# Per-group output projections gathered into runs of eight, and a reordered end, in an eight-core attention and feed-forward kernel

## What was changed

Groups 32 to 167 are taken in 17 runs of eight. The first one's room keeps the sum; a DMA adds the first half of each of the other seven to it, one after another (semaphores `d_run`, counted by `ADDED`), and one projection is made for the run at 124 steps after the base of its last group. The other 120 groups are projected each for itself. Rooms are no longer given in a fixed cycle but by a small planner, each group getting the one that is free first. The pitch is wider in three of four stretches. At the end the last two groups are projected at 96 steps from the last base, s is loaded ahead of x, and outputs 56 to 59 go to a room of `E_b` that is free by then.

```diff
-PITCH = [(0, 24.0), (640, 21.9), (2448, 22.6), (4096, 23.3)]
+PITCH = [(0, 24.0), (640, 22.4), (2448, 23.1), (4096, 23.4)]
...
+D_LAST = 96
...
-P_0, P_1 = 26, 170
-D_PADD = 100
-D_PAIR = 120
+P_0, P_1 = 32, 168
+RUN = 8
+D_PADD = 102
+D_RUN = 124
+
+
+def in_run(t):
     return P_0 <= t < P_1
+
+
+def head(t):
+    return t - (t - P_0) % RUN if in_run(t) else t
+
+
+def tail(t):
+    return head(t) + RUN - 1 if in_run(t) else t
 
 
 def proj_step(t):
     S = base(t + 1 if BATCH and t > N_A and t % 2 == 0 else t)
-    if paired(t):
-        return base(t) + D_PAIR
+    if in_run(t):
+        return base(t) + D_RUN
+    if t >= NG - 2:
+        return base(NG - 1) + D_LAST
...
-EARLY = [0, 1, 2, 3, 4, 6]
-CYCLE = [5] + [EARLY[(N_A + i) % 6] for i in range(6)]
-ROOM = [EARLY[t % 6] if t < N_A else CYCLE[(t - N_A) % 7] for t in range(NG)]
+def rooms():
+    free, room = [0] * NROOM, []
+    for t in range(NG):
+        r = min((r for r in range(NROOM) if t >= N_A or r != 5), key=lambda r: (free[r], (r - t) % NROOM))
+        room.append(r)
+        free[r] = proj_step(tail(t)) + 6 if head(t) == t else base(t) + D_PADD + 16
+    return room
+
+
+ROOM = rooms()
...
-PROJ_AT = [t for t in range(NG) if not paired(t) or t % 2 == 1]
+PROJ_AT = [t for t in range(NG) if tail(t) == t]
...
+        late_dn = E_b[:, ROOM[NG - 7] * 4096:ROOM[NG - 7] * 4096 + 2048]
+
         def dn(n):
+            if n // 4 == 14:
+                return late_dn[:, n % 4 * TT:(n % 4 + 1) * TT]
             return (gs if n // 4 % 2 == 0 else us)[:, n % 4 * TT:(n % 4 + 1) * TT]
...
+            load_sfin(12)
+            load_sfin(13)
             load_late_x(0)
             load_late_x(1)
             load_late_x(2)
             load_late_x(3)
-            load_sfin(12)
-            load_sfin(13)
...
                     e.wait_ge(d_fst[1], 16 * (NP // 2))
+                elif n // 4 == 14:
+                    e.wait_ge(p_ctx, N_PROJ[NG - 6])
                 elif n >= 8:
                     e.wait_ge(v_fin, 2 * (n - 8) + 2)
...
-                if v is not None and paired(v) and v % 2 == 1:
-                    e.wait_ge(d_pair[ROOM[v - 1]], 16 * PAIR_IN[v])
+                if v is not None and head(v) != v:
+                    e.wait_ge(d_run[ROOM[head(v)]], 16 * ADDED[v])
                 elif v is not None:
-                    e.wait_ge(p_ctx, N_PROJ[v + 2 if paired(v) else v + 1])
+                    e.wait_ge(p_ctx, N_PROJ[tail(v) + 1])
...
-                if paired(t):
-                    room = ROOM[t - 1]
-                    e.wait_ge(d_pair[room], 16 * PAIR_IN[t])
+                if in_run(t):
+                    room = ROOM[head(t)]
+                    e.wait_ge(d_run[room], 16 * ADDED[t])
...
-            def add_pair(t):
-                a, b = ROOM[t - 1], ROOM[t]
-                e.wait_ge(d_acc[a], 16 * IN_ROOM[t - 1])
+            def add_to_head(t):
+                a, b = ROOM[head(t)], ROOM[t]
+                if head(t) == t - 1:
+                    e.wait_ge(d_acc[a], 16 * IN_ROOM[t - 1])
+                else:
+                    e.wait_ge(d_run[a], 16 * ADDED[t - 1])
                 e.wait_ge(d_acc[b], 16 * IN_ROOM[t])
                 e.dma_start(out=E_b[:, a * 4096:a * 4096 + 2048], in_=E_b[:, b * 4096:b * 4096 + 2048],
-                            accum_op=ALU.add).then_inc(d_pair[a], 16)
+                            accum_op=ALU.add).then_inc(d_run[a], 16)
```

More of the change, by code:

```diff
@@ L131 @@
 BATCH = True
-P_0, P_1 = 26, 170
-D_PADD = 100
-D_PAIR = 120
-def paired(t):
+P_0, P_1 = 32, 168
[3 more added lines that the diff above has]
+def in_run(t):
     return P_0 <= t < P_1
+def head(t):
+    return t - (t - P_0) % RUN if in_run(t) else t
+def tail(t):
+    return head(t) + RUN - 1 if in_run(t) else t
 def proj_step(t):
     S = base(t + 1 if BATCH and t > N_A and t % 2 == 0 else t)
-    if paired(t):
-        return base(t) + D_PAIR
+    if in_run(t):
+        return base(t) + D_RUN
+    if t >= NG - 2:
+        return base(NG - 1) + D_LAST
     near = any(-160 <= S - STEPS * (NU + 32 * k) <= 0 for k in range(NTT))
@@ L151 @@
 NROOM = 7
-EARLY = [0, 1, 2, 3, 4, 6]
-CYCLE = [5] + [EARLY[(N_A + i) % 6] for i in range(6)]
-ROOM = [EARLY[t % 6] if t < N_A else CYCLE[(t - N_A) % 7] for t in range(NG)]
+def rooms():
[6 more added lines that the diff above has]
+ROOM = rooms()
 BEFORE = [max([v for v in range(t) if ROOM[v] == ROOM[t]], default=None) for t in range(NG)]
 IN_ROOM = [sum(ROOM[v] == ROOM[t] for v in range(t + 1)) for t in range(NG)]
-PROJ_AT = [t for t in range(NG) if not paired(t) or t % 2 == 1]
+PROJ_AT = [t for t in range(NG) if tail(t) == t]
 N_PROJ = [sum(v < t for v in PROJ_AT) for t in range(NG + 1)]
-PAIR_IN = [sum(ROOM[v - 1] == ROOM[t - 1] for v in range(1, t + 1, 2) if paired(v)) for t in range(NG)]
+ADDED = [sum(ROOM[head(v)] == ROOM[head(t)] for v in range(t + 1) if head(v) != v) for t in range(NG)]
 NZ = 1
@@ L197 @@
 EXP_T = table(LAST, lambda t: base(t) + D_EXP, range(NG))
-PADD_T = table(LAST, lambda t: base(t) + D_PADD, [t for t in range(1, NG, 2) if paired(t)])
+ADD_T = table(LAST, lambda t: base(t) + D_PADD, [t for t in range(NG) if head(t) != t])
 SUM_T = table(LAST, lambda t: base(t) + D_SUM, range(NG))
@@ L319, in x_of @@
             return xfin[n % 4] if n < 48 else late_x[n // 4 - 12][:, n % 4 * 512:(n % 4 + 1) * 512]
+        late_dn = E_b[:, ROOM[NG - 7] * 4096:ROOM[NG - 7] * 4096 + 2048]
         def dn(n):
+            if n // 4 == 14:
+                return late_dn[:, n % 4 * TT:(n % 4 + 1) * TT]
             return (gs if n // 4 % 2 == 0 else us)[:, n % 4 * TT:(n % 4 + 1) * TT]
         def dn4(gr):
+            if gr == 14:
+                return late_dn
             return (gs if gr % 2 == 0 else us)[:, :]
@@ L351, in build_program @@
         d_acc = [sem(f"d_acc{i}") for i in range(NROOM)]
-        d_pair = [sem(f"d_pair{i}") for i in range(NROOM)]
+        d_run = [sem(f"d_run{i}") for i in range(NROOM)]
         d_fq = [sem(f"d_fq{i}") for i in range(4)]
@@ L1242, in gpsimd_engine @@
                     add_halves(t)
-                for t in PADD_T[S]:
-                    add_pair(t)
+                for t in ADD_T[S]:
+                    add_to_head(t)
         block = ctx.enter_context(nc.Block())
```

## The computation

```python
xn = layernorm(x)                                    # x: 4 x 4096 x 2048, chunks c of 64
q, k, v = split(einsum('nlck,cki->nlci', xn, Wqkv) + bqkv)
scores = einsum('nlcd,nled->nldce', q, k) / 8        # channel d: 32 x 32 over the chunks
attn = softmax(scores, axis=-1)
ctx = einsum('nldcm,nlcd->nldm', attn, v)            # a sum over the chunk c
s = einsum('nlck,ko->nlco', ctx.transpose, Wout) + bout
fuse = silu((xn @ w_gate) * s_gate) * ((xn @ w_up) * s_up)     # 2048 -> 8192
g = silu((fuse @ w_down) * s_down)                             # 8192 -> 2048
x = x + s * g
```

## Where the time went without the edit

| | before |
|---|---|
| time of three runs, us | 2944.33, 3214.43 (median), 3483.7 |
| profiled execution, us | 2947.43 |
| its span on the slowest core (others), us | 2945.9 (2928.3 to 2944.5) |
| TensorE busy | 98% |
| VectorE busy | 91% |
| ScalarE busy | 72% |
| GpSimd busy | 16% |
| granted TensorE clock | 0.997 to 0.999 |
| DMA additions inside E_b | 328, 512 KB each, 5.6 us to landing |

### Its profile

One profiled execution on the slowest core, in us unless ns is written; L12 is line 12 of the kernel. 1 busy time (PEld: TensorE's weight loads), 2 busy tenths in 40 slices (PEclk: granted clock), 3 DMA queues, 4 the chain that ended last, 5 costly groups with the idle time before them and its releaser, 6 DMA issues.

```text
span 2945.9 us, 40970 instructions; the slowest of 8 cores (2928.3 to 2945.9 us)
## 1 busy us (share of the span) xinstructions
PE 2892.9 (98%) x14528; PEld 1316.0 (45%) x14528; DVE 2671.9 (91%) x2598; ACT 2121.0 (72%) x2123; POOL 479.4 (16%) x688
## 2 busy tenths in 40 slices
PE   6999999999999999999999999999999999999998
PEld 3444444444444444444444444444444444444443
DVE  5999999999999999999999999999998899999812
ACT  6878889999899998888888888884454554455411
POOL 1111111111111111111111111112221222222210
PEclk9999999999999999999999999999999999999999
DMA  9866558777677676666666656689899799989775
GB/s 287 254 208 175 156 151 210 190 186 180 169 191 173 165 173 157 154 147 147 145 149 142 143 139 157 142 251 275 239 275 325 233 273 341 264 235 312 236 222 174
DMA packets 241879, 599.97 MB, mean 204 GB/s; under 512 B 19728, under 2 KB 109840, under 8 KB 225808
## 3 DMA queue, kind: packets, MB, share of 16 engines
q0 software_dynamic: 97952, 405.33, 53.5%
q1 hardware_dynamic: 143008, 191.92, 21.5%
q10 hardware_dynamic: 720, 0.10, 0.0%
HBM read 227.15 MB, written 83.89 MB: 106 GB/s over the span
## 4 chain that ended last, share of the span: by engine, by line
PE 86%; DMA 4%; DVE 4%; issue 3%; ACT 2%; DVEq 0%; POOL 0%; SPq 0%; ACTq 0%; POOLq 0%
PE pb L1091 28%; PE pb L1055 26%; PE pb L1057 26%; PE pb L1125 3%; DMA E_b<-E_b 2%; PE pb L1105 2%; PE pb L1048 1%; DVE E_b L880 1%; DVE bst L757 1%; DMA fin<-s_d 1%; DVE z L897 1%; ACT E_b L693 0%; DMA xn<-x_tm 0%; DVE z L906 0%; DMA E_b<-x_tm 0%
## 5 line engine op out<-in xcount | busy, mean ns | idle before, releaser
L1055 PE MATMUL pb<-xn,wring 128*128 128x512 bf16 (+1 forms) x4112 | 1556.5, 379 | 4.7 <-ACT us L658 3.6
L1057 PE MATMUL pb<-xn,wring 128*128 128x512 bf16 (+1 forms) x4112 | 1555.1, 378 | 0.0
L693 ACT ACTIVATE E_b<-E_b 128x4096 bf16<-128x4096 bf16 x256 | 924.3, 3611 | 51.7 <-DVE E_b L889 51.0
L1055 PEld LDWEIGHTS pb<-xn,wring 128*128 128x128 bf16 x4112 | 402.4, 98 | 491.0 <-issue 50.0
L1091 PE MATMUL pb<-xn,wring 128*128 128x512 bf16 x2704 | 606.7, 381 | 3.3 <-ACT gs L673 3.3
L1057 PEld LDWEIGHTS pb<-xn,wring 128*128 128x128 bf16 x4112 | 402.7, 98 | 444.0 <-issue 0.8
L880 DVE TENSOR_TENSOR E_b<-qkv 128x4096 bf16<-128x4096 bf16 x256 | 584.6, 2284 | 7.2 <-PE pb L1125 6.7
L889 DVE TENSOR_TENSOR E_b<-E_b,smax 128x4096 bf16<-128x4096 bf16 x256 | 584.5, 2283 | 0.1
L937 DVE TENSOR_TENSOR E_b<-E_b,u_b 128x4096 bf16<-128x4096 bf16 x256 | 584.5, 2283 | 0.1
L1091 PEld LDWEIGHTS pb<-xn,wring 128*128 128x128 bf16 x2704 | 261.3, 98 | 319.4 <-issue 22.0
L1212 POOL DMA_DIRECT2D E_b<-E_b x256 | 228.5, 892 | 967.1 <-DVE E_b L937 940.1
(11 more groups left out here) (75 smaller groups left out, 1718.3 us busy)
## 6 DMA issues: line engine op xcount, KB each, us to landing
E_b<-E_b POOLq DMA_DIRECT2D x328, 512.0 KB, 5.6
wring<-wgu_pk POOLq DMA_DIRECT2D x92, 1024.0 KB, 5.8
wring<-wd_pk POOLq DMA_DIRECT2D x169, 512.0 KB, 5.9
wqkv_b<-wd_pk POOLq DMA_DIRECT2D x87, 512.0 KB, 6.5
fuse_d<-gs SPq DMA_DIRECT2D x128, 256.0 KB, 5.1
xn<-fuse_d SPq DMA_DIRECT2D x16, 2048.0 KB, 14.8
qkv<-qkv_d SPq DMA_DIRECT2D x120, 256.0 KB, 7.5
qkv_d<-fin SPq DMA_DIRECT2D x48, 512.0 KB, 7.5
```

The lines of the kernel that those rows point to most:

```text
L693: e.activation(ev, ev, AF.Exp)._wait_ge(v_msub, t + 1).then_inc(a_exp, 1)
L1055: e.matmul(pb[2 * (u % 2)][:, n0:n1], wring[:, w + c * 128:w + (c + 1) * 128], rv, start=(c == 0), stop=(c == CH - 1))
L1057: o = e.matmul(pb[2 * (u % 2) + 1][:, n0:n1], wring[:, w + (CH + c) * 128:w + (CH + c + 1) * 128], rv, start=(c == 0), stop=(c == CH - 1))
```

## Expected

The prediction took TensorE to set the time, with VectorE just behind. From 2946 us it took 26 for projections and 3 for the last-output wait, and added 2 for small waits: 2919 us, range 2904 to 2942 us.

## Measured

The kernel now needs 1.1% less time.

| | before | after |
|---|---|---|
| median of the runs, us (lowest to highest) | 3214.43 (2944.33 to 3483.7) | 2911.8 (2909.72 to 3306.01) |
| ratio of the times, 95% interval | | 0.9889 [0.9865, 0.9913] |
| span of the slowest core, profiled, us | 2945.9 | 2908.9 |
| mean span of the eight cores, us | 2937.3 | 2903.6 |
| TensorE's own time in projections, us | 109.9 | 78.6 |

Some executions of every kernel here have one die at a lower granted clock (0.87 in one of 3306 us); 3214.43 us is one of those, and the ratio compares the others. The change makes the kernel 1.1% faster: 32.7 us of 2944.5, the middle of the other two times before (2944.33 and 2944.74).

What follows compares the result with a forecast made beforehand.

Steps and rivals of the forecast that it cites:

- TensorE bounds the kernel: From 300 to 1960 us TensorE is busy over 99%, VectorE 95 to 97%; only TensorE's stream or waits move the end.
- 55 lone ones gone and 8 in couples come: TensorE's stream: 184 projections become 137; 55 at 0.55 us go and 8 at 0.50 us come, 26 us less.
- their price: TensorE's time held by projections: 0.55 us for a lone one, 1.00 us for two together.
- the wider pitch makes up for the shorter steps: Pitch 22.4 for 21.9 and 23.1 for 22.6 steps: VectorE, ScalarE and additions should keep their time per group.
- TensorE's wait of 3.3 us at the last outputs: Kernel's end: wait put down to the 24.7 us load of s; claimed to go, 3 us less in the sum.
- loading s ahead of x: Order of loads at the end: with the free room, claimed to remove TensorE's 3.3 us wait for the last outputs.
- TensorE's 8.3 us of waits on additions: TensorE's waits for DMA additions: left as they are, with no term in the sum.
- the 2 us that I gave back for small new waits: Kernel's end: later last projection and x loading in the last 48 us cost 1 to 3 us, summed as 2.
- The way to no gain: Crowded last 48 us, 12 us at the tail, and room waits at 17 run starts, 17 us: time 2948 us.

## Afterwards

### Why the forecast held in its mechanism and missed in its sizes

The main cause: TensorE is the engine that sets the end, and 47 projections fewer took 31.3 us out of its stream, where the mean span fell by 33.7. That is 188 matmuls fewer, and 51 fewer changes from the 128x128 matmuls to a projection's 128x64 ones and back ("entries": 98 lone projections became 43, and 43 couples of two side by side became 47). With runs of two in place of eight and all else as changed, the first down matmul (slot 256) began at 1976.3 us, as in the kernel before (1976.6), where runs of eight have 1946.1; timed, the kernel lost 26 us of the 32.7 it had gained.

- That TensorE bounds the kernel and the chain ends on its matmuls: right; it is 98% busy before and after.
- That there would be 47 projections fewer, 55 lone ones gone and 8 in couples come: right.
- **The step that failed: their price.** I said 0.55 us of TensorE for a lone one, 1.00 for a couple and 26 us in all. The starts of the matmuls have 0.648, 1.080 and 31.3 us. I read the 0.55 off the chain of waits, which credits 0.55 to the projection and puts 0.32 us on the next gate matmul, whose turn is 0.22; those 0.10 us are the projection's too. With the 46 couples taken apart, the same 548 matmuls in 46 entries more, TensorE's time in projections rose by the 9.9 us that 46 entries of 0.216 us make, and not by the 4.6 us that my prices give.
- That the wider pitch makes up for the shorter steps and VectorE stays just behind: it did stay behind, at 97.4 to 97.8% between 1200 and 1900 us, and the pitch is worth more than the prediction says. With the old pitch VectorE was at 98.5 to 98.9% there, and the kernel took 13 us more. How it holds TensorE up is not shown: of TensorE's 5.1 us of waits in that stretch 2.0 were for VectorE and 3.1 for ScalarE.
- That TensorE's wait of 3.3 us at the last outputs goes: right, but only three of the eight cores have it (3.3, 3.3 and 2.7 us); the new end put alone into the kernel before gave a ratio of 0.9993 [0.9981, 1.0005]. That loading s ahead of x has a part in it was wrong: with x first again the time stayed at 0.9881 of before. By the code it is the free room that frees TensorE, as outputs 56 to 59 no longer wait for one that needs the last s; the room was not taken back by itself.
- That TensorE's 8.3 us of waits on additions stay, a term put at nothing: wrong; 3.1 us were left on the slowest core, and they came back (9.1 us) with the old pitch. Against the 2 us that I gave back for small new waits stand 5.7 us of them, so 5.2 us less of the one and 3.7 us more of the other largely cancel: luck, not part of the reasoning.
- The way to no gain (a crowded end, waits for rooms at each run's start) did not come: the first load of s was in use 49 us before the end, and VectorE waited 3.9 us for rooms in all, 6.7 before.

The sum was 2919 us, 27 below the profiled span of 2946; the kernel takes 2911.8, and the ratio makes the gain 32.7 us. The base was left unsaid: I counted from the profiled execution and did not say that the median before is 3214.43 us. Counted from that median the same 2919 us is a gain of 9%, which is not what happened; 2944.33 us, a time before that fits the profile, stood beside it.

### What to carry to other kernels

On a bound TensorE, price a small matmul by the time from the last start before it to the first start behind it, less one ordinary gap; the piece that a chain of waits gives it leaves out what it does to its neighbour. Linear work that can be summed before the matrix product belongs on an engine or DMA with room, and small products of another tile shape belong side by side: 46 couples taken apart cost 9.9 us. When the bound engine's stream gets shorter, ask at once which engine now has too little time per item: here VectorE was 97% busy, and with the old pitch for its items 13 of the 33 us were gone.

### What the runs showed of the hardware

- Each entry of 128x64 matmuls into a stream of 128x128 ones, in and out again, costs 0.216 us of TensorE at a granted clock of 0.998, the time of one 512-column matmul, whether one projection follows or two (0.648 and 1.080 us). The Trainium skill, "TensorE: Matmul & The Clock Gate", section "Part 3: Packing small matmuls", has packed matmuls starting about 4 ns apart; the trace agrees, with 3 to 4 ns inside the pairs of a projection. Two pairs take 0.432 us, two turns of 0.216, so each pair runs side by side, and the rest goes with the change of shape; four 128x128 matmuls put into the same stream have no such gap in front of them (0.216 us).
- 47 additions of 512 KB more inside the same memory, 24.6 MB by DMA, raised the DMA share from 0.62 to 0.74 between 1200 and 1500 us and left an addition's median time to landing at 5.6 us.
